# Row-by-row fetches by SyncE alone, and 124 tiles of the second relation sum made from basis matrices

**Trace summary.** The page is one execution under the profiler, slowest core; times in us unless marked ns, Lnnn a source line. Parts: engine busy times, 40 slices in busy tenths (PEclk is TensorE's granted clock), DMA queues, the critical chain, the costliest instruction groups (busy, mean ns, idle before and its releaser), DMA issues. The chain is left out here.

```text
span 9301.0 us, 188665 instructions
## 1 busy us (share of the span) xinstructions
PE 7158.7 (77%) x38061; PEld 4825.2 (52%) x38181; DVE 6020.0 (65%) x20923; ACT 3135.1 (34%) x10551; POOL 6548.9 (70%) x6930
## 2 busy tenths in 40 slices
PE   6555546888797788877877857777577777899999
PEld 4222224434343333433333446666466666799999
DVE  6666645444444444456665567777677777799888
ACT  2222210000020000000000045555456655699998
POOL 3777777777716777767777677777577777477776
PEclk5555557666696666569899877777777777899999
DMA  4222224111153111121111122222222222211111
GB/s 120 89 86 88 86 80 100 55 55 55 54 226 102 55 55 55 54 55 55 54 54 54 50 63 61 61 61 61 51 61 61 61 61 60 83 53 53 52 53 51
DMA packets 326947, 637.93 MB, mean 69 GB/s; under 512 B 148074, under 2 KB 196373, under 8 KB 314392
## 3 DMA queue, kind: packets, MB, share of 16 engines
q0 software_dynamic: 220800, 413.59, 16.8%
q1 hardware_dynamic: 96916, 215.41, 6.9%
q10 hardware_dynamic: 8484, 1.48, 0.1%
HBM read 479.04 MB, written 150.92 MB: 68 GB/s over the span
## 5 line engine op out<-in xcount | busy, mean ns | idle before, releaser
L1195 POOL DMA_INDIRECT relsum_rows<-relation_table,tab_idx x1950 | 1839.9, 944 | 824.7 <-issue 505.7
L1254 PE MATMUL relsum_sums<-relsum_hot,relsum_rows 128*128 128x128 f32 x3900 | 1312.5, 433 | 506.3 <-DMA relsum_rows<-relation_table,tab_idx 451.7
L1254 PEld LDWEIGHTS relsum_sums<-relsum_hot,relsum_rows 128*128 128x128 f32 x3900 | 881.4, 273 | 1458.6 <-DMA relsum_rows<-relation_table,tab_idx 1410.7
L1059 POOL DMA_INDIRECT conv_rows<-tensor_table,src_idx x997 | 944.8, 948 | 406.5 <-issue 208.7
L1195 POOL DMA_INDIRECT gcnsum_rows<-x_table,src_idx x985 | 933.3, 948 | 329.6 <-issue 241.4
L1059 POOL DMA_INDIRECT gat1sum_rows<-gat_table,src_idx x977 | 925.7, 948 | 298.0 <-issue 228.8
L717 POOL DMA_INDIRECT records<-sort_recs,place_rows x968 | 926.8, 957 | 295.2 <-issue 295.2
L1059 POOL DMA_INDIRECT gat2sum_rows<-gat_table,src_idx x977 | 924.4, 946 | 298.0 <-issue 223.8
L1207 DVE TENSOR_SCALAR relsum_hot<-relsum_digits,dst_rel,w 128x128 f32<-128x128 f32 x1994 | 808.0, 406 | 421.4 <-issue 420.2
L1257 PE MATMUL relsum_streamed<-relsum_wide 128*128 128x512 bf16 x1874 | 1034.9, 552 | 0.0
L2292 ACT ACTIVATE conv_rows_attr<-conv_rows,conv_rec 128x64 f32<-128x64 f32 x2991 | 756.0, 334 | 53.2 <-SPq L2251 44.9
(11 more groups left out here) (422 smaller groups left out, 16183.1 us busy)
## 6 DMA issues: line engine op xcount, KB each, us to landing
relation_table<-table_row SPq DMA_DIRECT2D x30, 2048.0 KB, 6.3
relsum_rows_SP<-relation_table SPq DMA_DIRECT2D x2816, 0.5 KB
relsum_rows_ACT<-relation_table ACTq DMA_DIRECT2D x2816, 0.5 KB
relation_table<-sort_space SPq DMA_DIRECT2D x40, 1024.0 KB
gat1sum_side_rows<-gat_table SPq DMA_DIRECT2D x2560, 0.6 KB
gat2sum_side_rows<-gat_table SPq DMA_DIRECT2D x2560, 0.6 KB
relsum_rows<-relation_table,tab_idx POOLq DMA_INDIRECT x1950
place_lo_wide<-lo_rows SPq DMA_DIRECT2D x121, 256.0 KB
```

The costliest lines, as they stand in the source:

```text
L1059: pool.indirect_dma_start(bufs[:, t % depth, :], None, table, bass.IndirectOffsetOnAxis(ap=idx[:, t:t + 1], axis=0)).then_inc(landed[t % l ...
L1195: pool.indirect_dma_start(rows[:, t % depth, :], None, table, bass.IndirectOffsetOnAxis(ap=idx[:, t:t + 1], axis=0)).then_inc(landed[t % d ...
L1254: pe.matmul(bank[:, 0:P], tile_rows, hot[:, t % HOTS, :], start=True, stop=True).then_inc(s["multiplied"], 1)
```

**Starting point.**

| | us |
|---|---|
| median of 3 runs | 9301.6 (9300.49 to 9303.57) |
| profiled execution, own time | 9302.72 |
| its span | 9301.0 |
| TensorE matmul busy | 7158.7 (77%) |
| GpSimd busy | 6548.9 (70%) |
| VectorE busy | 6020.0 (65%) |
| ScalarE busy | 3135.1 (34%) |

**Computes.**

```python
def _rel_graph_conv(h, basis, coeff, bias, src, dst, etype, norm):
    W = jnp.einsum('rb,bdf->rdf', coeff, basis)      # 32 relations from 8 bases, 128 x 128
    Hr = jnp.einsum('nd,rdf->nrf', h, W)
    msg = Hr[src, etype] * norm
    agg = jax.ops.segment_sum(msg, dst, num_segments=N)
    return agg + bias
h = jax.nn.relu(_rel_graph_conv(feat, basis1, coeff1, bias1, ...))
out = _rel_graph_conv(h, basis2, coeff2, bias2, ...)
```

**Modification.**

- Row-by-row fetches are issued by SyncE alone: 16 tiles in each relation sum (20 and 24 before, on two engines) and 18 in the GCN sum (12 before), with a spacing of 50 tiles, 56 in the second relation sum, in place of 80.
- `second_table` also turns the hidden nodes back into rows, stores them (`hidden_rows`), and GpSimd gathers the source rows of 124 tiles there, beside the table.
- In the second relation sum these tiles (every seventh from 24) are not gathered. TensorE turns the rows, multiplies them with all 8 bases (two matmuls of 512 columns), VectorE and ScalarE weigh the eight products by the edge's coefficients into six parts, and TensorE multiplies the six parts with the one-hot matrix. The filler matmul goes from this sum.
- The mixing of the relation matrices moves from the count stage into the first batches of placing. In placing, the running counts of the 8 tiles of a batch are made by 8 wider matmuls and one copy in place of eight dependent steps.

```diff
 def count_edges(...):
-            def mix(c):
-                ...
-                pe.matmul(mix_ps[c % 4][:, :], coeff_t[:, :], basis[:, c * cols:(c + 1) * cols], start=True,
-                          stop=True).then_inc(s["mixed"], 1)
...
-                if 2 <= b < chunks + 2:
-                    mix(b - 2)
 def place_edges(...):
-    made_at = 1
+    made_at = groups + 5
...
+                for k in range(SB):
+                    mm = pe.matmul(taken[j][:, k:SB, 0:BLKS], hot_lo[:, j, k, :], over_rows(hot_hi[:, j, k, :], SB - k),
+                                   start=k == 0, stop=True, skip_group_check=True)
+                mm.then_inc(s["added"], 1)
                 for k in range(SB):
                     pe.matmul(own[j][:, k, 0:BLKS], earlier[:, j, k, :], hot_hi[:, j, k, :], start=k == 0, stop=True,
                               skip_group_check=True)
-                    if k:
-                        pe.wait_ge(s["taken_copied"], b * (SB - 1) + k)
-                        pe.matmul(own[j][:, k, 0:BLKS], hot_lo_t[:, j, k, :], taken_in[:, k % 2, :], start=False, stop=True,
-                                  skip_group_check=True)
-                    pe.matmul(taken[j][:, 0:BLKS], hot_lo[:, j, k, :], hot_hi[:, j, k, :], start=k == 0, stop=True,
-                              skip_group_check=True).then_inc(s["added"], 1)
...
+                if left:
+                    make(left.pop(0))
+                pe.wait_ge(s["taken_copied"], b + 1)
+                for k in range(1, SB):
+                    pe.matmul(own[j][:, k, 0:BLKS], hot_lo_t[:, j, k, :], taken_in[:, j, k - 1, :], start=False, stop=True,
+                              skip_group_check=True)
 def second_table(...):
+            for q, nodes in enumerate(quads):            # scalar: relu; tensor: transpose; vector: copy
+                ...
+            for q in range(1, len(quads), 2):            # sync
+                sp.wait_ge(s["turn_kept"], q + 1)
+                ...
+                sp.dma_start(hidden_rows.rearrange("(b p) f -> p b f", p=P)[:, own, :], node_rows[:, own, :]).then_inc(s["rows_out"], 16)
+            sp.wait_ge(s["rows_out"], 16 * (len(quads) // 2))
+            sp.sem_inc(stored[0], 16)
...
+        @block.gpsimd
+        def _(pool):
+            pool.wait_ge(s["rows_out"], 16 * (len(quads) // 2))
+            for n, t in enumerate(bases.tiles):
+                pool.indirect_dma_start(bases.stash(n), None, hidden_rows,
+                                        bass.IndirectOffsetOnAxis(ap=env.src_idx[:, t:t + 1], axis=0)).then_inc(s["early_in"], 16)
+            pool.wait_ge(s["early_in"], 16 * len(bases.tiles))
+class ByBases(Beside):
+    FIRST, STEP, QUADS = 24, 7, 31
+    TURN, MULTIPLY, WEIGH, KIND_MADE, KIND, MIX = 7, 5, 4, 0, 5, 8
+    PARTS = 6
+    def pe_at(self, pe, t):
+        if n is not None:                                # TURN tiles ahead
+            pe.wait_ge(s["kept"], self.turn_no["rows", n])
+            pe.transpose(self.turn_ps[:, 0:P], self.stash(n), self.env.ident[:, :]).then_inc(s["turned"], 1)
+        ...
+        if n is not None:                                # MULTIPLY tiles ahead
+            pe.wait_ge(s["kept"], self.turn_no["rows", n] + 1)
+            pe.wait_ge(s["weighed_dve"], n)
+            pe.wait_ge(s["weighed_act"], n)
+            for j in range(2):
+                mm = pe.matmul(self.made_ps[j][:, :], self.rows_t[:, :], self.basis[:, 4 * j:4 * j + 4, :].rearrange("d b f -> d (b f)"),
+                               start=True, stop=True)
+            mm.then_inc(s["made"], 1)
+    def dve_at(self, dve, t):
+        if n is not None:                                # WEIGH tiles ahead
+            dve.wait_ge(s["kept"], self.turn_no["mix", n // 4] + 1)
+            dve.wait_ge(s["made"], n + 1)
+            for b in range(2):
+                dve.tensor_scalar(self.halves[:, b, :], self.made_by(b), self.share_of(n, b), None, ALU.mult)
+            dve.drain()
+            for b in range(2):
+                last = dve.scalar_tensor_tensor(self.parts[:, b, :], self.made_by(2 + b), self.share_of(n, 2 + b), self.halves[:, b, :],
+                                                ALU.mult, ALU.add)
+            last.then_inc(s["weighed_dve"], 1)
+    def act(self, act):
+                ...
+                for b in range(4, BASES):
+                    last = act.activation(self.parts[:, b - 2, :], self.made_by(b), ACT.Identity, scale=self.share_of(n, b))
+                last.then_inc(s["weighed_act"], 1)
 def sum_over_slots(...):
-                if t in side_of:
+                if t in side_of or t in early:
                     continue
...
-                pe.matmul(bank[:, 0:P], tile_rows, hot[:, t % HOTS, :], start=True,
-                          stop=True).then_inc(s["multiplied"], 1)
+                for k, part in enumerate(tile_rows):
+                    mm = pe.matmul(bank[:, 0:P], part, hot[:, t % HOTS, :], start=k == 0, stop=k == len(tile_rows) - 1)
+                mm.then_inc(s["multiplied"], 1)
 def relational_layer(...):
-                       aside=(("SP", 222, 10), ("ACT", 262, 10)))
+                       aside=(("SP", 204, 16),))
-    sum_over_slots(env, "relsum2", env.tab_idx, table, env.w1, acc[:, 0:1, :], beside=FromX(), stream=512,
-                   aside=(("SP", 63, 12), ("ACT", 103, 12)))
+    sum_over_slots(env, "relsum2", env.tab_idx, table, env.w1, acc[:, 0:1, :], beside=bases, banks=4,
+                   aside=(("SP", 75, 16),), step=56, bases=bases)
 def gcn_layer(...):
-                   banks=5, stream=256, aside=(("SP", 79, 12),))
+                   banks=5, stream=256, aside=(("SP", 89, 18),))
```

More of the change, by code:

```diff
@@ L68 @@
 HOTS = 6
+HALVES = 2
 BIG = 1e30
@@ L262, in sort_edges @@
             "space": sb("space", [P, D * D // 2], F32),
+            "coeff_t": sb("coeff_t", [HALVES * len(relation_layers) * BASES, P], F32),
         }
         lo_rows = nc.dram_tensor("lo_rows", (EC, P), F16, kind="Internal").ap()
-        count_edges(env, inp, dst, records, relation_layers, weights_dram, lo_rows, parts)
-        place_edges(env, records, lo_rows, table, parts)
+        count_edges(env, inp, dst, records, relation_layers, lo_rows, parts)
+        place_edges(env, records, lo_rows, weights_dram, table, parts)
 def one_hots(dve, to, values, digits):
@@ L288, in count_edges @@
     pieces = [slice(at, min(EC, at + span)) for at in range(0, EC, span)]
[L289 to L293, removed]
+    halves = HALVES
     mixers = halves * len(layers)
@@ L318, in count_edges @@
         pad_rec = sb("pad_rec", [P, TILES - (N + E) // P, REC], F32)
-        coeff_t = sb("coeff_t", [mixers * BASES, P], F32)
-        mixed = sb("mixed", [P, 2, 2 * cols], F32)
-        low_i, top_i = (mixed[:, k, 0:EC].bitcast(I32) for k in range(2))
+        low_i, top_i = (sb(f"digit_i{k}", [P, EC], I32)[:, :] for k in range(2))
         basis = space[0:mixers * BASES, :]
@@ L325, in count_edges @@
         sums = ps("sums", [P, 512], F32)
-        mix_ps = [ps(f"mix{j}", [P, cols], F32) for j in range(4)]
         s = {n: env.sig(f"count_{n}").sem for n in (
             "tails", "loaded", "mix_loaded", "split", "prepared", "lo_turned", "lo_copied", "lo_stored",
-            "above_made", "hot", "counted", "count1_ready", "summed", "attrs_loaded", "attrs_staged", "mixed",
-            "mix_copied", "weights_in", "node_recs", "pads_written")}
-        mix_stored = [env.sig(f"count_mix_stored{h}").sem for h in range(2)]
+            "above_made", "hot", "counted", "count1_ready", "summed", "attrs_loaded", "attrs_staged",
+            "node_recs", "pads_written")}
         block = ctx.enter_context(nc.Block(no_gpsimd_drain=True))
@@ L372, in _ @@
             sp.dma_start(rows[at0:at0 + 1, tile0, :], pad_rec[at0:at0 + 1, 0, :]).then_inc(s["pads_written"], 16)
[L373 to L386, removed]
+            for piece in range(1, len(pieces)):
+                sp.wait_ge(s["attrs_staged"], piece)
+                load_attrs(pieces[piece])
             sp.wait_ge(env.sig("x_loaded").sem, 32)
             sp.wait_ge(s["lo_stored"], 16)
-            sp.wait_ge(s["weights_in"], 16)
+            sp.wait_ge(s["mix_loaded"], 32 * mixers)
             sp.wait_ge(s["pads_written"], 48)
@@ L479, in _ @@
             act.copy(lo_t[:, :, :].rearrange("r j e -> r (j e)"), turn_ps[0:SBATCHES, :]).then_inc(s["lo_copied"], 1)
[L480 to L496, removed]
+            act.wait_ge(s["loaded"], 4 * 3 * 16)
+            act.copy(recs[:, :, R_SRC], ints["src"][:, :])
+            act.copy(recs[:, :, R_W], floats["w"][:, :])
+            act.copy(recs[:, :, R_W1], floats["w1"][:, :])
+            for i, piece in enumerate(pieces):
+                width = piece.stop - piece.start
+                act.wait_ge(s["attrs_loaded"], 6 * 16 * (i + 1))
+                act.copy(recs[:, piece, R_EA:R_EA + 4], ea_in[:, 0:width, :])
```

(133 more changed lines are left out.)

129 lines of the change are left out of this document (111 added, 18 removed).

**Outcome.** New time over old: 0.9883, so faster.

The changed kernel took 9191.61 us (median of 6, 9189.38 to 9194.55) against 9300.7 us of the kernel before on the same chips: ratio 0.9883, 95% interval 0.987 to 0.9895, so 109 us or 1.2% faster. The profiled execution took 9185.77 us, its span is 9184.0 us, 117.0 less than the span before. The 8 us between the two differences lie in the profiled executions: that of the changed kernel is 5.8 us under its median, that of the kernel before 2.0 us over.

The account below looks back on a forecast made before the run. GpSimd's row gathers, 1.25 us a tile, were taken to bound the two relation sums. Second sum -125, second table +20, count -20, first sum +5, GCN sum -8 make -128 us: 9,173 us, range 9,125 to 9,250.

Parts of the forecast that it names:

- 116 gathers are worth 145 us: Second relation sum: gathers beside its loop fall from 973 to 857, 145 us less if other engines keep up.
- 20 us for bursts: Second relation sum: bursts cost some of the 145 us gain, leaving 125 us net.
- the clock would be high: Second relation sum: TensorE's granted clock, 0.64 before, expected high, as the 0.92 and 0.93 of GCN sum and table stage.
- The way to the other side: Second relation sum: clock stays low without filler, TensorE takes 10.8 us for seven tiles, kernel about 9,550 us; slower 0.07.
- the second table would take 20 us more: Second table: new transpositions and stored rows stand ahead of TensorE, busy 251 of 278 us; +20 us.
- the 124 early gathers fit beside it: Second table: the 124 early gathers need 155 us and fit beside the table.
- the count stage would lose 20 us: Count stage: VectorE waited 17.0 us for TensorE; with the mixes gone, 20 us less.
- placing would hide the mixing, +0: Placing: the mixes move here, where GpSimd's scatters bound the time; no term in the sum.
- the first sum +5: First relation sum: four gathers more, +5 us.
- the GCN sum -8: GCN sum: six gathers fewer, -8 us.
- SyncE alone keeps up with a tile in 50 or 56: Row-by-row fetches: SyncE's fetch of a tile takes about 51 us, under the new 58 to 62 us.
- the main term: Second relation sum: 116 fewer gathers beside its loop, less the cost of bursts, 125 us net gain.

**Why the prediction was right, and which term was mis-sized.**

The kernel was predicted at 9,173 us (9,125 to 9,250), 128 us faster; it took 9,191.6, 109 us faster. The main cause was the one forecast. The second relation sum was bound by GpSimd, which issues an indirect gather every 1.25 us; 116 of 973 gathers went from this loop, and its gathers span 91.5 us less. With the second table and this sum put back alone the kernel took 9,269.4 us, so tiles by bases are worth 78 us net. The rest, 33 us, came from the rest of the change, and in the trace nearly all of it from the count stage, 28.1 us. The trace has 117.0 us in all, 8 more than the medians, since the profiled executions lie off them; the stages below are from the traces.

- That 116 gathers are worth 145 us, less 20 us for bursts: the 145 was right as a ceiling, since with the work by bases left out the kernel took 9,132.9 us with the gathers at 1.25 us throughout. The 20 us was the term mis-sized: 53 us were given back. The prediction costed VectorE by its operations, 5.5 to 6.2 us for seven tiles where GpSimd needs 7.4 (14 old and 4 new operations at 0.29 us are 5.2; it measured 4.9). It left out that VectorE loads 16 window starts into registers at the head of every 16 tiles and executes nothing for 3.4 us then; the trace before has these idle times too, put down to "issue", and there they were hidden. It also passed over that the change cuts TensorE's banks in this sum from six to four (`banks=4`): TensorE can now run only four tiles ahead of VectorE's adds, so each halt stopped it for part of 3.4 us. It waited 220 us in a thousand for VectorE and only 16 for gathered rows, so nothing was left with which to catch up; before, the trace lists no wait of it for VectorE in this sum. The halts and four banks without the base work cost nothing (the 9,132.9 us above); the two cost 53 us together with it. With the loads left out the kernel took 9,134.6 us; with the same loads in fours 9,138.4 us. Six banks with the base work were not run. With the products and the weighing a tile earlier it took 9,206.6 us, so the order wasn't the reason.
- That the clock would be high: it was, 0.86 in the granted-clock column against 0.64. The ground given, that TensorE was busy 80 to 90% where the clock was high, doesn't carry it: its own rows have TensorE busy 79% at 0.64 (982 of 1,243 us) and 80% at 0.92 (876 of 1,100). That the forecast of the clock came true on this ground is luck. What the runs show is that the clock hangs on the base work, with which it was 0.86 and without which 0.50. At the low clock seven tiles would have needed about 10.8 us; measured were 7.95 in the trace (881 tiles in 1,000 us). The way to the other side, a clock that stays low once the filler is gone, didn't happen while the base work ran. It did fall to 0.50 with the base work left out, and cost nothing there. The Trainium skill, "TensorE: Matmul & The Clock Gate", section "What's actually happening", says that "the default state is throttled, and activity releases the throttle"; these stretches agree with it.
- That the second table would take 20 us more: it took 6.1. The relu, the transpositions and the stored rows ahead of the table added 9 us (first copy of the table 14.6 us after the first sum's last add, before 5.4), and its loop was 3 us shorter. That the 124 early gathers fit beside it held: they need 155 us of a stage of 226. The row of windows used for this stage was also cut wrongly: it began at 2,556 us, and the first sum's last add is at 2,614.7 us, so its first 59 us belong to the first sum and to no table; the stage took 220 us and not 278. Neither this nor the size changed the direction.
- That the count stage would lose 20 us: 28.1. The waits were read over a stretch from 60 us on, 17.0 us; over the whole stage VectorE waited 30.4 us for a TensorE that mixed between its counts, and 1.0 us after. That the mixing was the reason is read from the traces; no run takes it out alone.
- That placing would hide the mixing, +0 (measured +0.2), the first sum +5 (4.9), the GCN sum -8 (8.3): all held. So did that SyncE alone keeps up with a tile in 50 or 56: in the two relation sums it still waited 272.8 us, in 25 waits, for TensorE to free the buffers.

So two errors in its favour (14 and 8 us) set off most of the 33 us by which the main term was too large; that the total came so close to the forecast is luck to this extent.

**What to carry to other kernels.**

When work is moved off the engine that sets the pace, look at the idle times of the others and not at their busy columns alone: a regular idle time "issue" of an engine can be work that the columns don't show, here register loads, and it stops being free as soon as its neighbour has no slack. A sum of times would not have found it: VectorE's busy time and halts come to 6.4 us for seven tiles, under GpSimd's 7.4. What mattered was how long one halt is beside the buffers between the two engines, and the change itself had cut these from six to four; the same register loads in pieces of four gave back nearly all that 16 at once had cost. And where a wait names a late operand, look at whether the engine that makes it was behind for another reason before moving the operand forward.

**What the runs showed of the hardware that was not expected.**

- A halt of VectorE for 16 registers is 3.37 us, 0.21 us a register, with no instruction in the busy columns; a load of four stopped it for 0.75 us where it had nothing to wait for. The Trainium skill, "Runtime: NRT & Kernel Launch", section "Instruction fetch mechanics", states about 200 ns a register for the load instruction with which the runtime fills registers, which that page elsewhere describes as loads from HBM. Here they are filled from on-chip memory, and the measured number is about the same.
- The filler matmul kept nothing up that was needed for GpSimd's pace: without it and without base work the clock was 0.50, TensorE was busy 676 of 1,000 us, and GpSimd's gathers still came every 1.25 us.
- The early gathers beside the second table's stores (325 GB/s in that window, 0.84 of the DMA engines' time, against 287 GB/s and 0.68 before, from 2,615 to 2,834 us) slowed neither: the spacing of the gathers stayed 1.25 us, and the table's loop took 203 us from its first copy to its last, against 206.
